# Splitting the weights of layers 1 and 2 piece by piece in steps 4 to 11

## The edit

Only layer 0's weights are split ahead of step 0. Each of steps 4 to 11 takes one piece of the rest: w1 of layer 1 (two pieces), w2 of layer 1 (two), then the same for layer 2. A piece is loaded into `xin[1]`, the buffer of the residual, and split from there. TensorE waits for a layer's halves at the layer's first step (0, 8, 16). The raw w1 of layers 1 and 2 is still loaded into its old buffers as well, for the matmuls of `bias_shifts` in steps -3 and -2.

```diff
+    LATE = 4
...
             raw2 = [[... for k in range(K1)]
-                    for l in range(L - 1)]
+                    for l in range(1)]
...
-        raw2.append(hb)
+        late_rows = xin[1].rearrange("p t d -> p (t d)")
...
+        def late_piece(s):
+            if LATE <= s < LATE + 2 * K1 * (L - 1):
+                j = s - LATE
+                return 1 + j // (2 * K1), j % K1, j // K1 % 2
+            return None
...
 # SyncE, raw_weights
-                    sp.dma_start(raw2[l][k][:, :, :], w2[l]...).then_inc(w_in[l], 16)
+                    if l == 0:
+                        sp.dma_start(raw2[l][k][:, :, :], w2[l]...).then_inc(w_in[l], 16)
...
 # SyncE, body, after the store of unit s-2
+                if late_piece(s) is not None:
+                    l, k, second = late_piece(s)
+                    if s == LATE:
+                        sp.wait_ge(x1_ready, st.nth0(CH - 1))
+                    elif second and k:
+                        sp.wait_ge(w2_ready, K1 * l + k)
+                    elif second or k:
+                        sp.wait_ge(w1_ready, K1 * l + (K1 if second else k))
+                    else:
+                        sp.wait_ge(w2_ready, K1 * l)
+                    part = w2[l].rearrange("(c p) d -> p c d", p=P)[:, k * HC:(k + 1) * HC, :]
+                    sp.dma_start(xin[1][:, :, :] if second else late_rows,
+                                 part if second else w1[l, k * P:(k + 1) * P, :]).then_inc(late_in, 16)
...
 # TensorE, hidden(c)
-                    if s == c == 0:
-                        pe.wait_ge(w_hi_ready, 2 * K1 * L)
-                        pe.wait_ge(w1_ready, K1 * L)
-                        pe.wait_ge(w2_ready, K1 * L)
+                    if c == 0 and s in (0, CH, 2 * CH):
+                        pe.wait_ge(w1_ready, K1 * (l + 1))
                         pe.wait_ge(b1_ready, 1)
...
 # TensorE, second(r)
+                    if r == 0 and s in (0, CH, 2 * CH):
+                        pe.wait_ge(w2_ready, K1 * (l + 1))
...
 # ScalarE
+            def late_half(l, k, second):
+                act.wait_ge(late_in, 16 * (2 * K1 * (l - 1) + K1 * second + k + 1))
+                if second:
+                    act.activation(w2_hi[:, l, k * HC:(k + 1) * HC, :], xin[1][:, :, :], ACT.Copy).then_inc(w_hi_ready, 1)
+                else:
+                    act.activation(w1_hi[:, l, k, :], late_rows, ACT.Copy,
+                                   scale=g1_col[:, l, k:k + 1]).then_inc(w_hi_ready, 1)
...
-                    if -4 <= s <= -2:
-                        high_halves(s + 4)
+                    if s == -4:
+                        high_halves(0)
...
                 first_rows()
+                if late_piece(s) is not None:
+                    late_half(*late_piece(s))
                 if first_chunk:
...
 # VectorE
+            def late_low_half(l, k, second):
+                if not second:
+                    dve.wait_ge(w_hi_ready, 2 * K1 * l + k + 1)
+                    dve.scalar_tensor_tensor(out=w1_lo[:, l, k, :], in0=late_rows, ...).then_inc(w1_ready, 1)
...
-                    if -4 <= s <= -2:
-                        low_halves(s + 4)
+                    if s == -4:
+                        low_halves(0)
...
                 first_dots()
+                if late_piece(s) is not None:
+                    late_low_half(*late_piece(s))
...
 # GpSimd
+            def late_low_half(l, k, second):
+                if second:
+                    pool.wait_ge(w_hi_ready, 2 * K1 * l + K1 + k + 1)
+                    for c in range(HC):
+                        ins = pool.tensor_tensor(w2_lo[:, l, k * HC + c, :], xin[1][:, c, :],
+                                                 w2_hi[:, l, k * HC + c, :].bitcast(F32), ALU.subtract)
+                    ins.then_inc(w2_ready, 1)
...
                 residual_sum()
+                if late_piece(s) is not None:
+                    late_low_half(*late_piece(s))
```

More of the change, by code:

```diff
@@ L191, in build @@
         w_in = [sem(f"w_in{l}") for l in range(L)]
+        late_in = sem("late_in")
         zeroed = sem("zeroed")
@@ L400, in raw_weights @@
                     sp.dma_start(raw1[l][k][:, :], w1[l, k * P:(k + 1) * P, :]).then_inc(w_in[l], 16)
-                    sp.dma_start(raw2[l][k][:, :, :], w2[l].rearrange("(c p) d -> p c d", p=P)[
-                        :, k * HC:(k + 1) * HC, :]).then_inc(w_in[l], 16)
+                    if l == 0:
+                        sp.dma_start(raw2[l][k][:, :, :], w2[l].rearrange("(c p) d -> p c d", p=P)[
+                            :, k * HC:(k + 1) * HC, :]).then_inc(w_in[l], 16)
             def first_weights():
@@ L468, in body @@
                     sp.dma_start(dst, xo[:, :, :]).then_inc(y_out, 16)
+                if late_piece(s) is not None:
[11 more added lines that the diff above has]
+                                 part if second else w1[l, k * P:(k + 1) * P, :]).then_inc(late_in, 16)
                 if live(s - 1) and layer(s - 1) == L - 1:
+                    if s - 1 == U // G * CH - CH:
+                        sp.wait_ge(w2_ready, K1 * L)
                     sp.dma_start(xin[1][:, :, :], pick(r_u, st, group(s - 1))).then_inc(r_in, 16)
@@ L511, in bias_shifts @@
                 pe.wait_ge(const_in, 16 * 3)
-                pe.wait_ge(w_in[l], 16 * 2 * K1)
+                pe.wait_ge(w_in[l], 16 * (2 * K1 if l == 0 else K1))
                 for c in range(C):
@@ L848, in low_halves @@
                     dve.scalar_tensor_tensor(out=w1_lo[:, l, k, :], in0=raw1[l][k][:, :],
+                                             scalar=g1_col[:, l, k:k + 1], in1=w1_hi[:, l, k, :].bitcast(F32),
+                                             op0=ALU.mult, op1=ALU.subtract).then_inc(w1_ready, 1)
+            def late_low_half(l, k, second):
+                if not second:
+                    dve.wait_ge(w_hi_ready, 2 * K1 * l + k + 1)
+                    dve.scalar_tensor_tensor(out=w1_lo[:, l, k, :], in0=late_rows,
                                              scalar=g1_col[:, l, k:k + 1], in1=w1_hi[:, l, k, :].bitcast(F32),
```

## What the kernel has to compute

```python
h = relu(layernorm(x))
x = x + elu(softmax(mask0(leaky_relu(f1 + f2))) @ h)      # f1, f2: h through W_fc and W_attn
r = x
x = relu(layernorm(x))
for l in range(3):
    scores = leaky_relu(si[:, None] + sj[None, :] + attn_b[l])
    agg = softmax(masked(scores)) @ x
    h = layernorm(x + agg, g1[l], beta1[l])
    ff = gelu(h @ W1[l] + b1[l], approximate=False) @ W2[l] + b2[l]   # W1: 256 x 1024, W2: 1024 x 256
    x = layernorm(h + ff, g2[l], beta2[l])
out = r + x
```

## The kernel as it stood

| what | value |
|---|---|
| median of 3 runs | 2790.45 us (2789.67 to 2790.78) |
| the profiled execution: its time, its span | 2792.42 us, 2790.3 us |
| TensorE matmuls busy | 2666.8 us, 96% |
| VectorE busy | 2300.8 us, 82% |
| ScalarE busy | 2147.7 us, 77% |
| GpSimd busy | 1692.7 us, 61% |
| TensorE busy by tenths, 40 slices | 3 in the first, 5 in the second, 9 in 37, 7 in the last |
| VectorE busy by tenths, 40 slices | 6, then 9 in the next three, then mostly 8 |
| chain that ended last, by engine | PE 70%, DVE 14%, POOL 7%, issue 5%, ACT 3% |
| DMA | 201.34 MB, mean 72 GB/s; first slice 206 GB/s |

### Its profile

One profiled execution on the slowest core, in us unless ns is written; L12 is line 12 of the kernel. 1 busy time (PEld: TensorE's weight loads), 2 busy tenths in 40 slices (PEclk: granted clock), 3 DMA queues, 4 the chain that ended last, 5 costly groups with the idle time before them and its releaser, 6 DMA issues.

```text
span 2790.3 us, 53432 instructions
## 1 busy us (share of the span) xinstructions
PE 2666.8 (96%) x16771; PEld 2393.1 (86%) x16868; DVE 2300.8 (82%) x8507; ACT 2147.7 (77%) x3982; POOL 1692.7 (61%) x2197
## 2 busy tenths in 40 slices
PE   3599999999999999999999999999999999999997
PEld 3488989898888898898888898989888998999997
DVE  6998888889888888888888888888988777777774
ACT  4588888878787878787878787878877776776774
POOL 5656655656766565666666665555666644544655
PEclk7699999999999999999999999999999999999999
DMA  6211122212222221212221212121223111111111
GB/s 206 89 65 50 65 76 65 71 61 86 84 95 69 67 73 52 80 65 82 80 96 60 80 65 77 57 79 50 97 80 99 54 52 52 35 52 52 50 63 53
DMA packets 118014, 201.34 MB, mean 72 GB/s; under 512 B 12736, under 2 KB 85472, under 8 KB 117728
## 3 DMA queue, kind: packets, MB, share of 16 engines
q1 hardware_dynamic: 117728, 197.87, 21.8%
HBM read 113.95 MB, written 83.89 MB: 71 GB/s over the span
## 4 chain that ended last, share of the span: by engine, by line
PE 70%; DVE 14%; POOL 7%; issue 5%; ACT 3%; DMA 0%; DVEq 0%; SPq 0%; POOLq 0%; ACTq 0%
PE bank L579 33%; PE bank L564 26%; PE ps_u L538 5%; DVE g_lo L927 3%; DVE st L901 3%; POOL xo L363 3%; PE ps_u L620 2%; PE ps_s L533 2%; POOL rs L1211 2%; POOL hb L363 2%; DVE ub L982 1%; DVE ub L1012 1%; PE ps_s L525 1%; DVE vb L896 1%; ACT g_hi L802 1%
## 5 line engine op out<-in xcount | busy, mean ns | idle before, releaser
L579 PE MATMUL bank<-w_hi,g_hi 128*128 128x256 f32 x3072 | 893.0, 291 | 18.9 <-DVE g_lo L927 18.2
L579 PE MATMUL bank<-w_hi,g_lo 128*128 128x256 f32 x3072 | 866.2, 282 | 0.0
L579 PE MATMUL bank<-w_lo,g_hi 128*128 128x256 f32 x3072 | 864.9, 282 | 0.0
L802 ACT ACTIVATE g_hi<-bank,b_eff 128x512 fp32r<-128x512 f32 x768 | 529.1, 689 | 433.1 <-PE bank L564 427.2
L927 DVE TENSOR_TENSOR g_lo<-bank,g_hi 128x512 fp32r<-128x512 f32 x768 | 517.5, 686 | 178.3 <-ACT bank L804 165.4
L564 PE MATMUL bank<-zt_hi,w_hi 128*128 128x512 f32 x1536 | 646.6, 421 | 6.9 <-DVE g_lo L927 3.6
L564 PE MATMUL bank<-zt_hi,w_lo 128*128 128x512 f32 x1536 | 607.1, 395 | 0.0
L564 PE MATMUL bank<-zt_lo,w_hi 128*128 128x512 f32 x1536 | 606.2, 395 | 0.0
L579 PEld LDWEIGHTS bank<-w_hi,g_hi 128*128 128x128 f32 x3072 | 579.9, 189 | 30.4 <-DVE g_lo L927 29.1
L579 PEld LDWEIGHTS bank<-w_lo,g_hi 128*128 128x128 f32 x3072 | 580.5, 189 | 0.8
L579 PEld LDWEIGHTS bank<-w_hi,g_lo 128*128 128x128 f32 x3072 | 579.6, 189 | 0.0
(11 more groups left out here) (96 smaller groups left out, 4251.4 us busy)
## 6 DMA issues: line engine op xcount, KB each, us to landing
xb<-x_scratch SPq DMA_DIRECT2D x88, 512.0 KB, 3.9
x_scratch<-xo SPq DMA_DIRECT2D x64, 512.0 KB, 4.7
xin<-in_x SPq DMA_DIRECT2D x38, 512.0 KB, 5.8
r_scratch<-elu_r SPq DMA_DIRECT2D x32, 512.0 KB, 3.0
xin<-r_scratch SPq DMA_DIRECT2D x32, 512.0 KB, 4.7
out<-xo SPq DMA_DIRECT2D x32, 512.0 KB, 3.3
m<-m_scratch SPq DMA_DIRECT2D x96, 128.0 KB, 3.8
x_scratch<-h SPq DMA_DIRECT2D x24, 512.0 KB, 2.9
```

Of the source, the lines that this page charges most:

```text
L579: mm = pe.matmul(y, g[:, c, r * P:(r + 1) * P], w[:, l, c, :], start=(c == 0 and n == 0), stop=(c == C - 1 and n == 2))
L802: act.activation(g_hi[:, c, :], block_in, ACT.Gelu, bias=bias).then_inc(g_hi_ready, 1)
```

## Measured

About level: a run takes 0.24% less time than it did.

| | before | after |
|---|---|---|
| median | 2790.53 us (2788.47 to 2792.49, 14 runs) | 2784.07 us (2782.08 to 2785.99, 14 runs) |
| span of the profiled execution | 2790.3 us | 2784.2 us |

The ratio is 0.9976, interval 0.9969 to 0.9983: faster by 0.24%, 6.5 us. It was forecast as 2784.4 us. The profiled execution of the kernel after was the slowest of its 14 runs (2785.99 us). The total hides what happened: the start of the kernel became faster by far more than was forecast, and about half of that was lost again by step 12.

A forecast was written before the change was run, and what follows sets the result against it. Until about 150 us TensorE waits for a chain of small, mostly VectorE work; later TensorE is the limit. 2790.45 - 6.66 (pairs) - 1.0 (mutual slowing) + 1.6 (late pieces) = 2784.4 us, range 2781.5 to 2788.0.

The forecast's parts named there:

- That time won ahead of step 0 is kept: Start of the kernel: shortening the chain of small work, mostly VectorE's, that prepares the first units brings everything behind forward.
- but the first: Whole kernel: TensorE is the limit, at nine tenths or more in every slice of the page except the first.
- VectorE's two pairs of instructions for the low halves of w1, 6.66 us: Before step 0: w1 low halves of layers 1 and 2 leave the chain, 3.33 us a pair, saving 6.66 us.
- They and VectorE slow each other ... I add 1 us by estimate: Before step 0: GpSimd's layer 2 instructions and VectorE slow each other; removal, with a shorter mask sum, saves 1 us.
- GpSimd and the transfers have room: Steps 4 to 11: GpSimd's four instructions (2.9 us, steps 6, 7, 10, 11) and the 0.5 MB transfers were charged nothing.
- The slower outcome that the forecast feared most: Steps 5, 8 pass on 1.7 us each, copies add 1.2 us in eight steps: near 2795 us; slower, chance 0.04.
- VectorE's late pieces, 1.6 us by 0.8 us in steps 5 and 8: Ends of steps 5 and 8: a 1.7 us piece delays reading TensorE's banks; after slack, 0.8 us each, 1.6 us.

## Afterwards

### Why the time came out as forecast, and which steps were wrong

The time was forecast within 0.4 us, by luck: the gain from GpSimd's absence at the start was forecast 4.3 us too small, the cost of its pieces later was put at nothing and was 3.0 us, and a further 1.0 us was lost around a stretch at low clock. These errors cancelled.

**The main cause.** The change takes 11.8 us out of the start of the kernel, which VectorE bounds: the first row sums of step 0 (VectorE's sum of a unit's aggregate and its input rows, with which the steady steps begin) start at 122.36 us and not at 134.15 us. 6.5 us of it come with VectorE's own work that left; the other 5.3 us come because GpSimd's subtractions, off the chain of waits themselves, no longer stretch VectorE's instructions that are on it. With all pieces of steps 4 to 11 left out, the kernel took 2779.56 us beside 2791.33 us, 11.8 us less. In its profiled execution the lead, how much earlier the same instruction of TensorE starts than in the kernel before, is 11.3 us from the start and 1.5 us more from a stretch at half clock that only the kernel before had. The pieces in steps 4 to 11 then give back 4.6 us by the trace of the changed kernel, and 1.0 us more goes around its own stretch at low clock.

**That time won ahead of step 0 is kept: right.** TensorE is at nine tenths or more in every slice but the first two and the last, and the lead hardly moves from step 13 to step 26 (6.02 and 5.92 us). (The forecast said "but the first"; in the kernel before the second slice has 5 tenths and holds the last filling steps, and the last has 7. VectorE, said above to be at 9 tenths in the three slices behind the first, is so in two of them.)

**VectorE's two pairs of instructions for the low halves of w1, 6.66 us: right.** With only these left out, the row sums of step 0 came 6.5 us earlier and the kernel took 2785.67 us. (The 6.66 us hold 1.9 us of stretching by GpSimd: alone a pair takes 2.39 us and not 3.33 us.)

**"They and VectorE slow each other ... I add 1 us by estimate": the mechanism was right, the term mis-sized.** With only GpSimd's subtractions left out of the first steps, and VectorE's pairs still in place, the row sums came 7.6 us earlier and the kernel took 2784.14 us, although no GpSimd subtraction of weights was on the chain. On top of the pairs the term is worth 11.8 - 6.5 = 5.3 us, not 1. The forecast looked at how much GpSimd's instructions were stretched and at one VectorE instruction ahead of the pair. It misread the former: it set layer 2's eight subtractions (median 1038 ns) against 728 ns "for the others", but that median mixes layer 0's eight (718 to 729 ns) with layer 1's eight (722 to 1705 ns), so both groups moved were slow. And it did not look at the dots (VectorE's products of a row and a vector, summed), whose 0.86 us each (0.34 us when alone, by the chain) stood in the same chain. Three of the eight dots in each of two steps, the mask sum, the pair itself (3.33 us beside GpSimd, 2.39 us alone) and some small instructions behind it were longer.

The Trainium skill, page "SBUF — State Buffer", section "Who interferes with whom", states: "A DVE instruction with two SBUF inputs contends with a GpSimd instruction that reads SBUF". The trace agrees: dots (two inputs in SBUF) go from 0.41 to 0.93 us, a sum of two tiles from 0.68 to 1.20 us, while the maximum over scores that lie in PSUM takes 0.68 us in both kernels, beside GpSimd's subtractions before and without them after. Two inputs in SBUF are not the only case in this trace: `beta_row`, computed from one 128x256 tile in SBUF, took 0.71 us beside the subtractions and 0.30 us without them.

**"GpSimd and the transfers have room": wrong for GpSimd.** Room on the engine is not the price. Its pieces in steps 6, 7, 10 and 11 cost 3.0 us: without them the lead lost from step 4 to step 12 fell from 4.64 to 1.68 us. In step 11 four subtractions met four of VectorE's dots and stretched each from 0.42 to 0.95 us, in the step where VectorE has no idle time, and TensorE waited 1.33 us. In steps 7 and 10 the pieces cost 0.5 us each; there the trace shows what GpSimd does behind them, the last norm's scale and shift and then an inverse root for the next one, start later (the inverse root 1.3 us after its input was ready, with GpSimd busy up to then; before, 0.1 us). That this last delay is the whole of the 0.5 us is argued, not tested. For the transfers and ScalarE's copies the forecast held: with GpSimd's pieces left out, the four steps that then had only a transfer and a copy lost 0.06 us together. The slower outcome that the forecast feared most, 1.2 us for the copy in each of eight steps, did not come.

**VectorE's late pieces, 1.6 us by 0.8 us in steps 5 and 8: right, by a wrong duration.** Without GpSimd's pieces the steps lost 0.6 and 1.0 us. One piece takes 1.28 us, not 1.7 us. GpSimd works beside it here too, but starts after it, and then it is GpSimd's instruction that is stretched (four multiplications took 3.72 us and not 2.81 us in step 8).

**Not in the sum:** the granted clock. In the profiled execution of the changed kernel TensorE ran about half of 200 to 212 us at 1.2 GHz (granted clock 0.72, where the kernel before has 1.00 at the same place in its step), and of a lead of 11.66 us 10.68 us were left two steps on. That it is the clock that took the 1.0 us is read from one execution: the kernel without late pieces, the same up to step 4, had a granted clock of 1.00 there and lost nothing between steps 2 and 3.

The sum with the measured terms, by the trace: 6.5 + 5.3 - 3.0 - 1.7 - 1.0 = 6.1 us, the difference of the two spans (2790.3 - 2784.2 us). It is a way of sharing out, and no further proof, since 5.3 and 1.0 are themselves differences of leads in the same traces, and a lead repeats only within 0.9 us.

### What to carry to other kernels

When the duration of one and the same instruction differs by a factor of two between stretches, find the other engine that is at work in the slow one before pricing anything: work that is not on the chain of waits can still lengthen every instruction that is. GpSimd's work that leaves a VectorE-bound stretch should go where VectorE has idle time or works on instructions that were not stretched here, such as those that read PSUM (0.68 us with and without GpSimd); the same four subtractions cost nothing in step 6 and 1.7 us in step 11. And a total that comes out as forecast does not confirm the terms: follow the lead step by step through both traces.

### What the runs showed of the hardware

- VectorE and GpSimd went in step with each other: over GpSimd's four additions at 65.84 to 69.27 us (3.43 / 4 = 0.86 us each) VectorE's dots started every 0.86 us. A dot lost 0.52 us per instruction of GpSimd (0.93 - 0.41 us), a 128x1024 `scalar_tensor_tensor` 0.47 us (3.33 us a pair beside the subtractions, 2.39 us without).
- Which engine pays depended on which was already at work. A 128x1024 `scalar_tensor_tensor` took 1742 to 1745 ns for all six of the kernel before, each begun while GpSimd was in its additions or subtractions, and 1253 to 1283 ns for the four late ones, each begun with GpSimd idle. GpSimd started 0.16 to 0.59 us behind these four, and its own first instruction then took 1.26 to 1.71 us, where the next ones took 0.73 us.
- TensorE's granted clock fell to half for 4 to 9 us within single steps after it had idled 1 to 2 us (in the kernel before its 128x256 matmuls took 0.41 us and not 0.28 us from 259.3 to 262.5 us), but not each time: after the same idle time of 1.91 us the changed kernel without late pieces has no such stretch there and gains 1.5 us. Leads of 1 to 2 us between two traces can be the clock alone.
